# Cross-attention and mixture of experts: down products in plain float32

**Profiler page.** One profiled execution on the slowest core, in us unless ns is written; L12 is line 12 of the kernel. 1 busy time (PEld: TensorE's weight loads), 2 busy tenths in 40 slices (PEclk: granted clock), 3 DMA queues, 4 the chain that ended last, 5 costly groups with the idle time before them and its releaser, 6 DMA issues.

```text
span 218.1 us, 2582 instructions
## 1 busy us (share of the span) xinstructions
PE 179.4 (82%) x786; PEld 125.0 (57%) x786; DVE 168.4 (77%) x384; ACT 124.8 (57%) x210; POOL 94.1 (43%) x85
## 2 busy tenths in 40 slices
PE   1269393653899999959999989859999997999992
PEld 0137242532575767737776657736776674767671
DVE  1869957998987899994899889985647979657551
ACT  3043761153677655677785635776594476576751
POOL 0625405496078335832275427802251733243440
PEclk9999969555999999988999999976999999999998
DMA  5970000000000000000010000000100000010001
GB/s 181 348 263 0 0 2 0 3 0 0 0 0 2 3 0 0 2 0 0 3 48 2 0 0 6 0 0 0 48 3 0 0 0 0 0 53 2 0 0 48
DMA packets 2594, 5.53 MB, mean 25 GB/s; under 512 B 252, under 2 KB 1276, under 8 KB 2324
## 3 DMA queue, kind: packets, MB, share of 16 engines
q1 hardware_dynamic: 2148, 4.96, 6.3%
q10 hardware_dynamic: 432, 0.40, 1.0%
HBM read 4.32 MB, written 1.05 MB: 25 GB/s over the span
## 4 chain that ended last, share of the span: by engine, by line
PE 53%; DVE 31%; issue 7%; ACT 3%; POOL 3%; DMA 2%; DVEq 0%; ACTq 0%; POOLq 0%
PE yacc L621 8%; PE yacc L625 6%; PE yacc L622 6%; PE hid L621 6%; PE hid L622 5%; PE hid L625 5%; DVE xn L448 5%; PE cbc L657 4%; DVE score L511 3%; DVE rowmax L515 2%; DVE rowsum L519 2%; POOL rstd L287 2%; DVE lead L551 2%; PE sc_a L741 2%; DVE hin L584 2%
## 5 line engine op out<-in xcount | busy, mean ns | idle before, releaser
L326 POOL TENSOR_TENSOR hin_lo<-hin,hin_hi 128x512 fp32r<-128x512 f32 x36 | 48.6, 1354 | 60.3 <-ACT hin_hi L363 60.3
L363 ACT ACTIVATE hin_hi<-hin 128x512 fp32r<-128x512 f32 x72 | 43.2, 630 | 24.2 <-DVE hin L584 24.1
L584 DVE TENSOR_TENSOR hin<-silu,cbc 128x512 f32<-128x512 f32 x64 | 40.8, 679 | 11.0 <-PE cbc L657 6.1
L354 ACT ACTIVATE silu<-hid 128x512 f32<-128x512 f32 x64 | 36.6, 597 | 10.6 <-PE hid L625 9.2
L621 PE MATMUL hid<-x2t_hi,wup_hi 128*128 128x512 f32 x72 | 32.8, 456 | 0.0
L592 DVE TENSOR_TENSOR hin_lo<-hin,hin_hi 128x512 fp32r<-128x512 f32 x36 | 26.5, 735 | 8.2 <-ACT hin_hi L363 6.7
L298 POOL TENSOR_TENSOR score<-score,rowmax 128x512 f32<-128x512 f32 (+1 forms) x15 | 18.8, 1250 | 31.8 <-DVE rowmax L515 31.8
L621 PE MATMUL yacc<-hin_hi,wdn_hi 128*128 128x512 f32 x72 | 32.4, 450 | 0.0
L622 PE MATMUL hid<-x2t_hi,wup_lo 128*128 128x512 f32 x72 | 30.2, 419 | 0.0
L625 PE MATMUL hid<-x2t_lo,wup_hi 128*128 128x512 f32 x72 | 29.8, 414 | 0.0
L625 PE MATMUL yacc<-hin_lo,wdn_hi 128*128 128x512 f32 x72 | 28.9, 402 | 0.0
(11 more groups left out here) (140 smaller groups left out, 301.2 us busy)
## 6 DMA issues: line engine op xcount, KB each, us to landing
wup<-in_w_up_t SPq DMA_DIRECT2D x1, 1152.0 KB, 8.1
wdn<-in_w_down_t SPq DMA_DIRECT2D x1, 1152.0 KB, 11.3
xin<-in_x SPq DMA_DIRECT2D x4, 256.0 KB, 8.1
out<-x SPq DMA_DIRECT2D x4, 256.0 KB, 2.0
msk<-in_mask SPq DMA_DIRECT2D x1, 256.0 KB, 8.5
cst<-in_query_in SPq DMA_DIRECT2D x1, 142.5 KB, 3.9
value_s<-in_value_in ACTq DMA_DIRECT2D x1, 132.0 KB, 4.1
rows_s<-in_rows_in ACTq DMA_DIRECT2D x1, 132.0 KB, 5.7
```

Of the source, the lines that this page charges most:

```text
L326: nc.gpsimd.tensor_tensor(hin_lo[:, n % LONG], hin[:, n % RING], hin_hi[:, n % LONG].bitcast(F32), ALU.subtract).then_inc(lo1_ready, 1)
L354: nc.scalar.activation(silu[:, n % RING], hid[n % FC][:, :], ACT.Silu).then_inc(silu_ready, 1)
L363: nc.scalar.activation(hin_hi[:, n % LONG], hin[:, n % RING], ACT.Copy).then_inc(hi_ready, 1)
L584: nc.vector.tensor_tensor(hin[:, n % RING], silu[:, n % RING], cbc[:, :], ALU.mult).then_inc(scaled_ready, 1)
```

**Old kernel.**

| | before |
|---|---|
| median of 3 runs | 218.92 us |
| profiled execution, span | 218.1 us |
| TensorE busy (matmul) | 179.4 us, 82% |
| VectorE busy | 168.4 us, 77% |
| ScalarE busy | 124.8 us, 57% |
| GpSimd busy | 94.1 us, 43% |
| mean granted TensorE clock | 0.925 |
| `hin_hi` on ScalarE, L363 | 72 of 630 ns, 43.2 us |
| `hin_lo` on VectorE, L592 | 36 of 735 ns, 26.5 us |
| `hin_lo` on GpSimd, L326 | 36 of 1354 ns, 48.6 us |

**Task.**

```
x = x + xattn(layernorm(x), ctx, ctx, mask)      # x: (4, 512, 128), ctx: (4, 32, 128), 16 heads
xt = layernorm(x)                                # then the experts, width 128 -> 256 -> 128
logits = xt @ router_w.T + router_b              # 8 experts, the best 2 of softmax, renormalised
h = einsum('td,efd->tef', xt, w_up)
y = einsum('tef,edf->ted', silu(h), w_down)
out = einsum('ted,te->td', y, combine)           # combine: weight of each token and expert, mostly 0
hs = einsum('td,sfd->tsf', xt, shared_w_up)      # one shared expert, for every token
out = out + einsum('tsf,sdf->td', silu(hs), shared_w_down)
x = x + out
```

**Patch.** The down product of a chunk becomes one plain float32 matmul call, of the float32 weight and the scaled activations as they are. The rounded form and the remainder, of the activations (`hin_hi`, `hin_lo`) and of the down weights (`wdn_hi`, `wdn_lo`), are no longer made. The rings of `silu` and `hin` grow from 4 to 6 chunks, and the down products of an expert are issued one slot earlier: right behind the up products of the expert two places later, no longer behind its `cbc` matmul.

```
-RING, LONG = 4, 6
+RING = 6
-DOWN_LAG = 5
+DOWN_LAG = 4
-DOWN_HI, DOWN_LO = [6, 8, 9], [10, 13, 15]
...
 # GpSimd
-                if slot % 2 == 0 and 0 <= k < NK:
-                    n = FC * k + 1
-                    pool.wait_ge(hi_ready, n + 1)
-                    nc.gpsimd.tensor_tensor(hin_lo[:, n % LONG], hin[:, n % RING], hin_hi[:, n % LONG].bitcast(F32),
-                                            ALU.subtract).then_inc(lo1_ready, 1)
...
-                for c in range(WCUT):
-                    if slot == DOWN_LO[c]:
-                        pool.wait_ge(downw_hi, c + 1)
-                        nc.gpsimd.tensor_tensor(wdn_lo[:, c], wdn[:, c], wdn_hi[:, c].bitcast(F32), ALU.subtract).then_inc(downw_lo, 1)
...
 # ScalarE
+                if n >= RING:
+                    act.wait_ge(down_done, n - RING + 1)
+                dst = hin if shared(n // FC) else silu
+                nc.scalar.activation(dst[:, n % RING], hid[n % FC][:, :], ACT.Silu).then_inc(silu_ready, 1)
-            def round_chunk(n):
...
-                nc.scalar.activation(hin_hi[:, n % LONG], hin[:, n % RING], ACT.Copy).then_inc(hi_ready, 1)
...
-                for c in range(WCUT):
-                    if slot == DOWN_HI[c]:
-                        act.wait_ge(in_down, 16)
-                        nc.scalar.activation(wdn_hi[:, c], wdn[:, c], ACT.Copy).then_inc(downw_hi, 1)
...
 # VectorE
-                    n = FC * (k - 1)
-                    dve.wait_ge(hi_ready, n + 1)
-                    nc.vector.tensor_tensor(hin_lo[:, n % LONG], hin[:, n % RING], hin_hi[:, n % LONG].bitcast(F32),
-                                            ALU.subtract).then_inc(lo0_ready, 1)
...
 # TensorE
             def down(n):
...
-                pe.wait_ge(hi_ready, n + 1)
-                split_product(yacc[:, :], (weight(wdn_hi, n), weight(wdn_lo, n)), (hin_hi[:, n % LONG], hin_lo[:, n % LONG]),
-                              start=(c == 0), stop=(c == NU - 1),
-                              low=((lo0_ready, lo1_ready)[n % FC], n // FC + 1)).then_inc(down_done, 1)
+                if shared(n // FC):
+                    pe.wait_ge(silu_ready, n + 1)
+                else:
+                    pe.wait_ge(scaled_ready, scaled_upto(n))
+                nc.tensor.matmul(yacc[:, :], weight(wdn, n), hin[:, n % RING], start=(c == 0), stop=(c == NU - 1)).then_inc(down_done, 1)
...
-                if slot % 2 == 1 and 0 <= k < NK:
+                if slot % 2 == DOWN_LAG % 2 and 0 <= k < NK:
                     for c in range(FC):
                         down(FC * k + c)
```

More of the change, by code:

```diff
@@ L153, in xattn_moe @@
         wup, wup_hi, wup_lo = (sb(n, [D, WCUT, NU * P // WCUT], t) for n, t in (("wup", F32), ("wup_hi", F32R), ("wup_lo", F32R)))
-        wdn, wdn_hi, wdn_lo = (sb(n, [P, WCUT, NU * D // WCUT], t) for n, t in (("wdn", F32), ("wdn_hi", F32R), ("wdn_lo", F32R)))
+        wdn = sb("wdn", [P, WCUT, NU * D // WCUT])
         kt = sb("kt", [D, B, CTX])
@@ L196, in xattn_moe @@
         hin = sb("hin", [P, RING, S])
-        hin_hi, hin_lo = sb("hin_hi", [P, LONG, S], F32R), sb("hin_lo", [P, LONG, S], F32R)
         yt = sb("yt", [D, S])
@@ L221, in xattn_moe @@
         up_done, down_done, outt_done = sem("up_done"), sem("down_done"), sem("outt_done")
-        ctxrep_ready, upw_hi, downw_hi = sem("ctxrep_ready"), sem("upw_hi"), sem("downw_hi")
+        ctxrep_ready, upw_hi = sem("ctxrep_ready"), sem("upw_hi")
         xnt_copied, qhi_ready, prob_ready, pt_copied, rspread_ready, rsumt_ready = sem("xnt_copied"), sem("qhi_ready"), sem("prob_ready"), sem("pt_copied"), sem("rspread_ready"), sem("rsumt_ready")
-        x2hi_ready, tanh_ready, silu_ready, hi_ready, yt_ready = sem("x2hi_ready"), sem("tanh_ready"), sem("silu_ready"), sem("hi_ready"), sem("yt_ready")
+        x2hi_ready, tanh_ready, silu_ready, yt_ready = sem("x2hi_ready"), sem("tanh_ready"), sem("silu_ready"), sem("yt_ready")
         dve_step = sem("dve_step")
@@ L232, in xattn_moe @@
         logit_ready, lead_ready, parts_ready, combt_ready, scaled_ready = sem("logit_ready"), sem("lead_ready"), sem("parts_ready"), sem("combt_ready"), sem("scaled_ready")
-        lo0_ready, res_ready = sem("lo0_ready"), sem("res_ready")
+        res_ready = sem("res_ready")
         pool_step = sem("pool_step")
         rstd_ready, rstd2_ready, shifted_ready = sem("rstd_ready"), sem("rstd2_ready"), sem("shifted_ready")
-        xb_ready, kblk_ready, downw_lo, lo1_ready = sem("xb_ready"), sem("kblk_ready"), sem("downw_lo"), sem("lo1_ready")
+        xb_ready, kblk_ready = sem("xb_ready"), sem("kblk_ready")
         def shared(k):
@@ L320, in _ @@
             for slot in range(SLOTS):
-                k = expert_in(slot) - 1
-                if slot % 2 == 0 and 0 <= k < NK:
-                    n = FC * k + 1
-                    pool.wait_ge(hi_ready, n + 1)
-                    nc.gpsimd.tensor_tensor(hin_lo[:, n % LONG], hin[:, n % RING], hin_hi[:, n % LONG].bitcast(F32),
-                                            ALU.subtract).then_inc(lo1_ready, 1)
                 for b in range(B):
                     attention(b, slot)
-                for c in range(WCUT):
-                    if slot == DOWN_LO[c]:
-                        pool.wait_ge(downw_hi, c + 1)
-                        nc.gpsimd.tensor_tensor(wdn_lo[:, c], wdn[:, c], wdn_hi[:, c].bitcast(F32), ALU.subtract).then_inc(downw_lo, 1)
                 for b in range(1, B):
@@ L408, in _ @@
                 k = expert_in(slot)
-                if 0 <= k < NK:
+                if slot % 2 == 0 and 0 <= k < NK:
                     for c in range(FC):
-                        (silu_chunk, round_chunk)[slot % 2](FC * k + c)
+                        silu_chunk(FC * k + c)
                 f, s = divmod(slot - UP0 - OUT_COPY, SLOTS_OF_BATCH)
@@ L581, in scale_chunk @@
                 dve.wait_ge(cbc_done, (k // NE) * E + k % NE)
-                if n >= RING and n % FC == 1:
-                    dve.wait_ge(lo1_ready, (n - RING) // FC + 1)
                 nc.vector.tensor_tensor(hin[:, n % RING], silu[:, n % RING], cbc[:, :], ALU.mult).then_inc(scaled_ready, 1)
@@ L587, in _ @@
                 k = expert_in(slot)
-                if slot % 2 == 0 and 0 <= k - 1 < NK:
-                    n = FC * (k - 1)
-                    dve.wait_ge(hi_ready, n + 1)
-                    nc.vector.tensor_tensor(hin_lo[:, n % LONG], hin[:, n % RING], hin_hi[:, n % LONG].bitcast(F32),
-                                            ALU.subtract).then_inc(lo0_ready, 1)
                 if slot % 2 == 1 and 0 <= k < NK and not shared(k):
@@ L660, in down @@
                 c = n % NU
-                if n < NU and n % (NU // WCUT) == 0:
-                    pe.wait_ge(downw_lo, n // (NU // WCUT) + 1)
                 if n == 0:
+                    pe.wait_ge(in_down, 16)
                     pe.wait_ge(score_evac, 2 * NT)
```

**Estimate beforehand.** TensorE was taken to bound the kernel where the change acts. From 218.9 us, plus 11.5 for plain products, less 4, 3 and 1.5 from freed engines, plus 0.7 for the lag, gave 222.6; forecast 222.5 us, between 217 and 227.5.

**Outcome.** The kernel now needs 5.5% more time.

The changed kernel takes 230.61 us (median of 4, 228.56 to 232.14) against 218.72 us before: 1.055 times the time, interval 1.045 to 1.064. It is slower by 5.5%, and lies above the range of 217 to 227.5 us.

A forecast was written before the change was run, and what follows sets the result against it.

The forecast's parts named there:

- plain products cost 11.5 us: Down products on TensorE: each of 72 costs 0.16 us more, an expert 0.32 us, 11.5 us over 36 experts if unhidden.
- freed engines give back 8.5 us: Where TensorE idles: 4 us in the first batch's router, 3 us in other gaps (98 to 150 us), 1.5 us in prologue.
- the shorter lag costs 0.7 us: TensorE at the router product: one slot's down products move ahead, no longer filling the wait for the parts; 0.7 us charged.
- The 4 us of the first router: First batch, TensorE's 5.87 us wait for the router's parts, beside GpSimd's weight subtraction: 4 us taken back.
- The 1.5 us for the prologue: In the prologue: 1.5 us taken back by removing rounding and remainder work.

**Why the prediction was wrong.**

The forecast was 222.5 us, between 217 and 227.5, by this sum: plain products cost 11.5 us, freed engines give back 8.5 us, the shorter lag costs 0.7 us. The kernel took 230.61 us.

**Main cause.** The loss comes from the shorter lag between up and down products, not from the plain products. Cutting the lag from 5 to 4 slots in the kernel before, with its three float32r matmuls, gave 231.56 us against 218.95 us. Keeping plain products and putting the lag back gave 217.53 us, 0.986 times before. Most of it is one instruction: the copy of the batch's finished sum on ScalarE, whose slot is reckoned from the lag. Issuing that copy one slot later in the changed kernel brought 230.61 us down to 220.84 us.

**How it works.** ScalarE takes its instructions in program order. The copy waits for the last down product of the batch, and the shorter lag put it ahead of the exponentials of a later batch and the SiLU of the next expert, both of whose inputs were ready before its own. After the first batch ScalarE stood 6.84 us at the copy, then did exponentials (1.47 us) and a table load (1.28 us), and only then the SiLU that TensorE needed, so TensorE idled 3.06 us. With the lag of 5 the copy was issued in the slot of that SiLU, behind it; with 4 it went into the slot before, while its input, the last down product, still came behind the up products that the SiLU reads. It is the order and not the amount of work: with the copy one slot later ScalarE did the same work (83.9 us busy, against 83.6 us), and the kernel took 9.8 us less. The page "PSUM — Partial Sum Buffer" of the Trainium skill (Engine vs sequencer instructions) calls the queues of ScalarE, VectorE and GpSimd strict FIFO. The trace agrees: the SiLU's input was complete at 98.16 us, and it started at 104.14 us.

**With the clock the stall cost twice its length.** Views of stretches (stretch in us, its length, busy us and count of each engine, then granted clock, DMA share, GB/s), of the changed kernel in the two experts behind the copy:

```profile
95.20:104.80 9.60, 6.54 (x17) 3.68 (x16) 1.17 (x4) 3.92 (x5) 0.00 (x0) 0.68 0.00 0
104.80:111.40 6.60, 6.60 (x16) 3.68 (x16) 2.65 (x4) 2.10 (x4) 0.00 (x0) 0.59 0.00 0
...
100.00:103.00 3.00, 1.72 (x7) 0.51 (x5) 0.14 (x1) 2.13 (x3) 0.00 (x0) 1.00 0.00 0
104.00:110.00 6.00, 5.21 (x9) 3.16 (x10) 2.42 (x3) 2.89 (x6) 0.00 (x0) 0.50 0.00 0
```

and of the kernel with the copy one slot later:

```profile
94.00:100.00 6.00, 6.00 (x17) 3.48 (x16) 1.26 (x3) 3.17 (x5) 0.00 (x0) 0.65 0.00 0
100.00:104.00 4.00, 4.00 (x19) 2.28 (x16) 2.41 (x4) 1.68 (x3) 0.00 (x0) 1.00 0.00 0
```

Both work one expert at about half clock (1.2 GHz) behind the wait for the router's parts. Without the stall the next one runs at 2.4 GHz. In the changed kernel too the clock was back at 1.00 from 100 to 103 us; then it fell during the stall, which began at 101.73 us, and stood at 0.50 from 104 to 110 us, so the next expert was slow too. The two experts took 16.14 us and 10.04 us; of the 6.1 us between them 3.06 us are the idle, and most of the rest is the second expert at half clock (6.58 us after the stall, 4.01 us without it).

**The second batch lost in another way.** There the copy stood ahead of the tanh that makes the experts' weights from the router's logits. In the changed kernel (ScalarE, then VectorE):

```profile
148.96 0.60 ACT L388 ACTIVATE yt<-yacc 128x512 f32<-128x512 f32 x1 [5.56 <-PE yacc L631]
149.45 0.20 ACT L374 ACTIVATE tanh<-lead 128x4 f32<-128x4 f32 x1
```

```profile
149.75 0.17 DVE L531 TENSOR_SCALAR topw<-tanh 128x4 f32<-128x4 f32 x1 [2.32 <-ACT tanh L374]
```

VectorE waited 2.32 us for a tanh of 0.20 us, and TensorE in turn 2.79 us for the parts, against 0.50 us with the copy one slot later. From the start of the expert ahead of this wait to that of the third behind it the changed kernel took 19.60 us (145.58 to 165.18), the other 15.32 us (138.19 to 153.51): 4.3 us. The two places give 10.4 us of the 11.7 us between the two profiled executions (229.4 and 217.7 us); 1.06 us more lie ahead of the first up product (43.59 and 42.53 us), where the kernels do the same. The two executions lie further apart than the medians (9.8 us).

**Step by step.**

- "The shorter lag moves the down products of one slot ahead of the router product, so they no longer fill the wait for the parts behind it; I charge 0.7 us": this is the step that failed. The effect is there (TensorE idles 3.71 us for the parts of the second batch, and 1.88 us with the lag put back), but it is the smaller half. The whole lag costs 13.1 us with plain products (230.61 less 217.53), and 9.8 us of it, the place of the copy on ScalarE, stood in no term of the sum. The kernel reckons `OUT_LAG` as `2 * NE + DOWN_LAG - 1` and the copy's slot as `OUT_LAG - 2`; I followed the lag on TensorE alone and never asked where ScalarE would now stand still.
- Plain products cost 0.32 us an expert, 11.5 us if nothing hid them: the size was right (3.62 us an expert in place of 3.29 us), the sum was not. With the plain products alone, all roundings still made, the kernel took 224.50 us, 5.5 us more. So an exposed price times all experts was an upper bound, and I used it as the term. Of the 6 us between them, 3.7 us fell into waits that TensorE had anyway: its idle time behind 44 us shrank from 16.3 to 12.6 us. The rest was not taken apart; from 97 to 110 us the granted clock was 1.00, against 0.89 before. This run also had the longer rings, and waited for the remainder ahead of the whole product, so the 5.5 us are not the products alone. "FP8 and Floating Point Precision" of the Trainium skill (TensorE Precision Notes) gives four passes for true float32. The trace is near it: 0.86 us for a product, 0.23 us for one float32r matmul, 3.7 times.
- Freed engines give back 8.5 us: 7.0 us, give or take 1 us, by the difference of the kernels with and without the roundings at the old lag. The 4 us of the first router came as 4.28 us, and the two comparisons shrank from 2.21 us to 0.54 us once GpSimd's subtraction of the weights was gone. "SBUF — State Buffer" of the Trainium skill (Who interferes with whom) has such a rule: a VectorE instruction with two SBUF inputs contends with a GpSimd instruction that reads SBUF. The trace agrees: beside the subtraction (3.59 us for two) the comparisons took 2.21 us, beside a single GpSimd instruction of 1.05 us they took 0.54 us, and in the next batch, with GpSimd idle, 0.29 us. The 1.5 us for the prologue did not come: the first up product started at 43.59 us, and at 43.69 us before.
- Two errors met in the sum. Products and freed engines together were forecast at +3 us and measured at -1.4 us; the lag was forecast at +0.7 us and measured at +13.1 us.

**Left open.** With the copy one slot later the kernel is still 3.3 us over the one with the lag put back (220.84 and 217.53 us). The longer wait for the second batch's parts (3.70 and 1.88 us) is the largest piece seen; the transposes and the addition of the finished sum, whose slots are reckoned from the lag too, also stayed one slot early there. The rest I didn't take apart. And in the kernel with float32r products and the short lag the copy alone was not put back, so its trace shows the same stalls, but not how much of its 12.6 us (231.56 less 218.95) they make.

**What to carry to other kernels.**

When a schedule constant changes, follow every engine's program order around each instruction that waits for the moved work, not only the engine that does it: an engine that is busy a third of the time can still hold up the one that bounds the kernel, if an early-placed wait stands ahead of work that is ready. Price a change of a product's form by running it at the old schedule: here the form and the freed engines were a gain of 1.4%, hidden under a loss of 13.1 us that one constant brought. And a stall of the matmul engine can cost more than its length: here the granted clock fell to half during 3 us of idle, and the next expert paid for it.

**What the runs showed of the hardware.**

- The granted clock was back at 1.00 (100 to 103 us) one expert behind a wait of TensorE of 3.71 us, fell again during a stall of 3.06 us, and stood at 0.50 from 104 to 110 us. Without the stall it was 1.00 from 100 to 104 us. The stall's true price was about twice its length (6.1 us).
- Plain float32 and float32r matmuls follow one another in the stream of an expert nearly without a gap (granted clock 1.00): 3.62 us hold six float32r matmuls of 0.23 us, two products of 0.86 us and one bf16 matmul of 0.23 us, which leaves 0.29 us for all changes of form; before the change 0.30 us were left of 3.29 us (13 matmuls of 0.23 us, 2.99 us).
